# First layer's matmuls of two of seven groups split into high and low parts, from the sixth quad on

**Profile.** How to read it: one execution, slowest core, us unless ns; L and a number is a source line. 1 busy time by engine, 2 the same in 40 slices (tenths; PEclk the granted TensorE clock), 3 DMA queues, 4 the chain that set the end, 5 groups by cost and what they waited for, 6 DMA issues and landing times.

```text
span 1285.7 us, 20725 instructions
## 1 busy us (share of the span) xinstructions
PE 1253.3 (97%) x5482; PEld 935.4 (73%) x5482; DVE 1016.8 (79%) x2940; ACT 868.5 (68%) x2839; POOL 972.1 (76%) x843
## 2 busy tenths in 40 slices
PE   2999999999999999999999999999999999999999
PEld 1776777777787777777777777777778777777777
DVE  4888888888758888888856888888875888768983
ACT  3666777777647777777746777777754777657872
POOL 7778898888847888888856888888875888746640
PEclk9999999999999999999999999999999999999999
DMA  6423632223330233333212332222332122320200
GB/s 173 102 62 87 158 74 52 58 67 71 71 70 7 67 70 71 72 71 71 58 25 61 71 71 65 53 47 56 67 70 70 23 56 66 71 69 4 53 2 1
DMA packets 130302, 81.37 MB, mean 63 GB/s; under 512 B 91255, under 2 KB 98935, under 8 KB 130056
## 3 DMA queue, kind: packets, MB, share of 16 engines
q1 hardware_dynamic: 119794, 77.27, 25.1%
q0 software_dynamic: 10240, 2.64, 3.1%
q10 hardware_dynamic: 150, 0.12, 0.0%
HBM read 73.42 MB, written 3.94 MB: 60 GB/s over the span
## 4 chain that ended last, share of the span: by engine, by line
PE 89%; DVE 3%; POOL 2%; DMA 2%; ACT 2%; issue 1%; SPq 0%; ACTq 0%; DVEq 0%; POOLq 0%
PE x_ps L530 14%; PE y_dve L551 11%; PE y_dve L552 11%; PE y_act L551 10%; PE y_dve L553 10%; PE y_act L552 10%; PE y_act L553 10%; PE g_ps L582 5%; PE g_ps L568 3%; POOL e L450 2%; DVE partial L833 1%; ACT scaled L686 1%; DMA rotated<-e_rows 1%; POOL partial L490 1%; PE x_ps L568 1%
## 5 line engine op out<-in xcount | busy, mean ns | idle before, releaser
L686 ACT ACTIVATE scaled<-y_act,ec 128x128 f32<-128x128 f32 x2556 | 731.9, 372 | 368.3 <-PE y_act L553 367.3
L833 DVE SCALAR_TENSOR_TENSOR partial<-y_dve,ec,partial 128x128 f32<-128x128 f32 x2544 | 698.9, 340 | 220.6 <-PE y_dve L553 202.6
L490 POOL TENSOR_TENSOR partial<-partial,scaled 128x512 f32<-128x512 f32 x383 | 496.6, 1297 | 102.3 <-ACT scaled L686 76.3
L450 POOL DMA_INDIRECT e<-in_table,ids_all x320 | 306.2, 957 | 56.7 <-issue 23.6
L551 PE MATMUL y_dve<-k1h,x1h 128*128 128x512 f32 x641 | 324.8, 507 | 3.3 <-DVE partial L833 2.2
L551 PE MATMUL y_act<-k1h,x1h 128*128 128x512 f32 x639 | 282.6, 442 | 1.4 <-issue 1.2
L552 PE MATMUL y_dve<-k1l,x1h 128*128 128x512 f32 x641 | 251.4, 392 | 0.0
L553 PE MATMUL y_dve<-k1h,x1l 128*128 128x512 f32 x641 | 250.2, 390 | 0.0
L552 PE MATMUL y_act<-k1l,x1h 128*128 128x512 f32 x639 | 249.9, 391 | 0.0
L553 PE MATMUL y_act<-k1h,x1l 128*128 128x512 f32 x639 | 249.1, 390 | 0.0
L490 POOL TENSOR_TENSOR partial<-scaled 128x512 f32<-128x512 f32 x128 | 165.5, 1293 | 108.9 <-ACT scaled L686 102.5
(11 more groups left out here) (140 smaller groups left out, 629.5 us busy)
## 6 DMA issues: line engine op xcount, KB each, us to landing
rotated<-e_rows SPq DMA_DIRECT2D x93, 560.0 KB
rotated<-e_rows SPq DMA_DIRECT2D x93, 80.0 KB
e<-in_table,ids_all POOLq DMA_INDIRECT x320, 6.5
ebd<-ec SPq DMA_DIRECT2D x256, 10.0 KB
G<-in_k_t SPq DMA_DIRECT2D x5, 512.0 KB, 5.6
k<-in_k_t SPq DMA_DIRECT2D x1, 2560.0 KB, 16.2
e_rows<-e SPq DMA_DIRECT2D x31, 80.0 KB, 2.4
e_rows<-e SPq DMA_DIRECT2D x31, 40.0 KB, 2.8
```

Of the source, the lines that this page charges most:

```text
L450: pool.indirect_dma_start(e[n % 3][:, g * D:(g + 1) * D], None, table, bass.IndirectOffsetOnAxis(ap=ids_all[:, n, g:g + 1], axis=0))\
L490: nc.gpsimd.tensor_tensor(into, first, scaled[:, i % RING, :], ALU.add).then_inc(sum_step, 1)
L686: ins = nc.scalar.activation(scaled[:, i % RING, k * P:(k + 1) * P], y_act[i % YA][:, k * P:(k + 1) * P], ACT.Copy, scale=ec[n % 4][:, j, ...
L833: nc.vector.scalar_tensor_tensor(out=into, in0=y_dve[i % YD][:, k * P:(k + 1) * P], scalar=ec[n % 4][:, j, m:m + 1], in1=into if c else su ...
```

**Starting point.**

- time, median of three: 1286.56 us
- the profiled execution's own time: 1287.45 us
- its span: 1285.7 us
- TensorE busy: 1253.3 us (97%)
- VectorE busy: 1016.8 us (79%)
- ScalarE busy: 868.5 us (68%)
- GpSimd busy: 972.1 us (76%)
- chain that ended last, TensorE's share: 89%
- granted TensorE clock: 1.00

**Computes.**

```python
x = x0                                   # (1024, 40, 16)
for k in (k0, k1, k2):                   # each (128, H, 40)
    x = jnp.einsum('bhd,bmd,ohm->bod', x, x0, k)
    outputs.append(jnp.sum(x, axis=-1))
z = jnp.concatenate(outputs, axis=1)     # (1024, 384)
h = jnp.concatenate([z, dense_ctx], axis=1)
h = relu(h @ W_top1 + b_top1); h = relu(h @ W_top2 + b_top2); y = h @ W_top3
```

**Patch.** From quad 5 on, the first two groups of layer 1 no longer run as one float32 matmul each: ScalarE copies their rows to a rounded high part, VectorE subtracts it to get the low part, in place, and TensorE runs three float32r matmuls. The weights of the two groups are split once, in block 4. The copy of the first rows and the pair products get other slots. The loads of the dense weights are issued one quad earlier, the low parts of the first half of z are written over z itself, and the splits of z, of the first dense weights (now in three pieces) and of the context are spread over quads 27 to 30.

```diff
-FRONT = {"first": (-24,), "pair": (-20, -13, -6, 2), "layer1": (1, 3, 5, 7, 8, 10, 11), "scalars": (17,),
-         "ec": (17,), "x1_high": (12,), "x1_low": (13,), "z1": (14,)}
+SPLIT_FROM, SPLIT_GROUPS = 5, PAIRS[0][1]
+FRONT = {"first": (-14,), "pair": (-12, -1, 2, 5), "layer1": (1, 3, 5, 7, 8, 10, 11), "scalars": (17,),
+         "ec": (17,), "x1_high": (12,), "x1_low": (13,), "z1": (14,), "rows_high": (-9,), "rows_low": (-6,)}
-FRONT_OF_4 = {**FRONT, "first": (-17,), "pair": (-15, -11, -6, 2)}
+FRONT_OF_4 = {**FRONT, "first": (-17,), "pair": (-15, -8, 0, 4)}
...
+                if n >= SPLIT_FROM and g < SPLIT_GROUPS:
+                    pe.wait_ge(k0l_ready, 1)
+                    pe.wait_ge(rows_low_ready, n - SPLIT_FROM + 1)
+                    nc.tensor.matmul(x1_ps[:], k0h[:, g, :], rows_high[:, g, :], start=(g == 0), stop=False)
+                    nc.tensor.matmul(x1_ps[:], k0l[:, g, :], rows_high[:, g, :], start=False, stop=False)
+                    nc.tensor.matmul(x1_ps[:], k0h[:, g, :], rows_low[n % 2][0:GP, g, :], start=False, stop=False)\
+                        .then_inc(l1_step, 1)
+                    return
                 nc.tensor.matmul(x1_ps[:, at:at + cols], k0s[:, g, :], rotated[n % 2][0:GP, g, at:at + cols],
...
+            def take_rows(v):      # ScalarE
+                act.wait_ge(pair_ready, len(PAIRS) * v + 1)
+                act.wait_ge(l1_step, GROUPS * (v - 1) + SPLIT_GROUPS)
+                nc.scalar.copy(rows_high[:], rotated[n % 2][0:GP, 0:SPLIT_GROUPS, :]).then_inc(rows_high_ready, 1)
...
+            def take_rows(v):      # VectorE
+                dve.wait_ge(rows_high_ready, n - SPLIT_FROM + 1)
+                nc.vector.tensor_tensor(rows_low[n % 2][0:GP, 0:SPLIT_GROUPS, :], rotated[n % 2][0:GP, 0:SPLIT_GROUPS, :],
+                                        rows_high[:].bitcast(F32), ALU.subtract).then_inc(rows_low_ready, 1)
...
-        SPLITS_AT = {(BLOCKS - 7, 4): 0, (BLOCKS - 7, 7): 1, (BLOCKS - 6, 4): 2, (BLOCKS - 4, 4): 3, (BLOCKS - 4, 8): 4,
-                     (BLOCKS - 3, 4): 5}
+        HIGHS_AT = {(BLOCKS - 20, 2): 0, (BLOCKS - 16, 2): 1, (BLOCKS - 12, 2): 2, (BLOCKS - 8, 2): 3, (BLOCKS - 8, 6): 4,
+                    (BLOCKS - 6, 0): 5, (BLOCKS - 6, 4): 6, (BLOCKS - 5, 2): 7}
+        LOWS_AT = {(BLOCKS - 20, 5): 0, (BLOCKS - 16, 5): 1, (BLOCKS - 12, 5): 2, (BLOCKS - 8, 5): 3, (BLOCKS - 8, 9): 4,
+                   (BLOCKS - 6, 3): 5, (BLOCKS - 6, 8): 6, (BLOCKS - 5, 6): 7}
...
-                if (b, a) == (BLOCKS - JB - 2, 0):
+                if (b, a) == (BLOCKS - 2 * JB, 0):
```

More of the change, by code:

```diff
@@ L150 @@
 for _name in FRONT:
-    for _v in range(1, len(UNITS)):
+    for _v in range(SPLIT_FROM + 1 if _name.startswith("rows") else 1, len(UNITS)):
         for _i in range(len(FRONT[_name])):
@@ L185, in cin_tower @@
         e = [sb(f"e{i}", [P, EACH * D]) for i in range(3)]
-        rotated_even = sb("rotated0", [P, GROUPS + 1, QC])
+        rotated_even, late_low = shared("rotated0", [P, GROUPS + 1, QC])
         rotated_odd, rotated_late = shared("rotated1", [P, GROUPS + 1, QC])
         rotated = [rotated_even, rotated_odd]
+        rows_low = [late_low, rotated_late]
+        rows_high = sb("rows_high", [GP, SPLIT_GROUPS, QC], F32R)
         k0s = sb("k0s", [GP, GROUPS, P])
+        k0h = sb("k0h", [GP, SPLIT_GROUPS, P], F32R)
+        k0l = sb("k0l", [GP, SPLIT_GROUPS, P], F32R)
         x1h = [sb(f"x1h{i}", [P, QC], F32R) for i in range(2)]
@@ L212, in cin_tower @@
         ident = sb("ident", [P, P])
-        z = [sb(f"z{i}", [P, B]) for i in range(3)]
+        z, z_low = zip(*(shared(f"z{i}", [P, B]) for i in range(3)))
         late = rotated[0][:].rearrange("p g c -> p (g c)")
@@ L226, in cin_tower @@
         b2s = sb("b2s", [P, F2])
-        rows_late = rotated_late[:].rearrange("p g c -> p (g c)")
         G_half = G_late[:, M1 * TB * BB:2 * M1 * TB * BB]
@@ L233, in pieces @@
             return [buffer[:, k * QC:(k + 1) * QC] for k in range(first, first + count)]
-        w1z_hi, w1z_lo = rows_late[:, 0:3 * H1], rows_late[:, 3 * H1:6 * H1]
+        w1z_hi, w1z_lo = pieces(G_half, 3, 3), pieces(late_low[:].rearrange("p g c -> p (g c)"), 0, 3)
         relu = [*pieces(rotated_odd[:].rearrange("p g c -> p (g c)"), 6, 2),
@@ L243, in cin_tower @@
         z_hi = [pieces(G_half, 0, 3), pieces(k1h, 5, 3)]
-        z_lo = [pieces(G_half, 3, 3), [*pieces(k1h, 8, 2), *pieces(k1l, 0, 1)]]
+        z_lo = [[z_low[i][:, half * QC:(half + 1) * QC] for i in range(3)] for half in range(2)]
         h_hi = {(half, 0): pieces(k1l, 1, F1) for half in range(2)}
@@ L268, in cin_tower @@
         ids_in, k0_in, k2_in, late_in = sem("ids_in"), sem("k0_in"), sem("k2_in"), sem("late_in")
-        ids_first_in = sem("ids_first_in")
+        ids_first_in, w1_in = sem("ids_first_in"), sem("w1_in")
         k1_in = [sem(f"k1_in{part}") for part in range(CHUNKS // 2)]
@@ L295, in cin_tower @@
         split_low, h_high, h_low = sem("split_low"), sem("h_high"), sem("h_low")
+        k0h_ready, k0l_ready, rows_high_ready, rows_low_ready = (
+            sem("k0h_ready"), sem("k0l_ready"), sem("rows_high_ready"), sem("rows_low_ready"))
         STORES, LOADS = 2, TURNS
@@ L330, in block_count @@
             return MC * (V_AT[b, ND[b] - 1] + 1)
-        LATE = 11 * 16
+        LATE = 10 * 16
         K1_PARTS = CHUNKS // 2
@@ L417, in _ @@
                     load(UNIT_OF_QUAD[n + 3])
+                if n == QUADS - 2:
+                    sp.wait_ge(l1_step, GROUPS * (len(UNITS) - 1))
+                    sp.dma_start(w1z, w1[0:3 * P, :].rearrange("(k p) n -> p k n", p=P)).then_inc(w1_in, 16)
+                    sp.dma_start(w2s, w2.rearrange("(k p) n -> p k n", p=P)).then_inc(late_in, 16)
+                    sp.wait_ge(context_cleared, 1)
+                    for rows in CONTEXT_ROWS:
+                        sp.dma_start(w1d[rows, :], w1[3 * P:3 * P + DC, :]).then_inc(late_in, 16)
+                        sp.dma_start(dense[rows, :], dense_t).then_inc(late_in, 16)
                 if n + 1 < QUADS:
@@ L425, in _ @@
                     sp.dma_start(b2s[:], b2).then_inc(late_in, 16)
[L426 to L432, removed]
             sp.wait_ge(mlp_out, len(JOBS))
@@ L435, in _ @@
             sp.wait_ge(out_done, 16)
-        SPLITS = [*((z[i][:, 0:QC], z_hi[0][i], z_lo[0][i]) for i in range(3)), (w1z_flat, w1z_hi, w1z_lo),
+        SPLITS = [*((z[i][:, 0:QC], z_hi[0][i], z_lo[0][i]) for i in range(3)),
+                  *((w1z[:, i, :], w1z_hi[i], w1z_lo[i]) for i in range(3)),
                   (w1d, w1d_split, None), (dense, dense_split, None), (w2_flat, w2_hi, w2_lo), (w3s[:], w3_hi, w3_lo),
                   *((z[i][:, QC:2 * QC], z_hi[1][i], z_lo[1][i]) for i in range(3))]
-        SPLIT_W1, SPLIT_CONTEXT, SPLIT_W2, SPLIT_W3, SPLIT_Z = 4, 6, 7, 8, 9
-        SPLITS_AT = {(BLOCKS - 7, 4): 0, (BLOCKS - 7, 7): 1, (BLOCKS - 6, 4): 2, (BLOCKS - 4, 4): 3, (BLOCKS - 4, 8): 4,
-                     (BLOCKS - 3, 4): 5}
+        SPLIT_CONTEXT, SPLIT_W2, SPLIT_W3, SPLIT_Z = 8, 9, 10, 11
+        HIGHS_AT = {(BLOCKS - 20, 2): 0, (BLOCKS - 16, 2): 1, (BLOCKS - 12, 2): 2, (BLOCKS - 8, 2): 3, (BLOCKS - 8, 6): 4,
+                    (BLOCKS - 6, 0): 5, (BLOCKS - 6, 4): 6, (BLOCKS - 5, 2): 7}
+        LOWS_AT = {(BLOCKS - 20, 5): 0, (BLOCKS - 16, 5): 1, (BLOCKS - 12, 5): 2, (BLOCKS - 8, 5): 3, (BLOCKS - 8, 9): 4,
+                   (BLOCKS - 6, 3): 5, (BLOCKS - 6, 8): 6, (BLOCKS - 5, 6): 7}
         @block.gpsimd
@@ L494, in _ @@
                     gather(2 + q // EACH, q % EACH)
-                if (b, a) == (BLOCKS - JB - 2, 0):
+                if (b, a) == (BLOCKS - 2 * JB, 0):
                     pool.wait_ge(l1_step, GROUPS * (len(UNITS) - 1))
+                    pool.wait_ge(scalars_turned, len(UNITS) - 1)
                     nc.gpsimd.memset(context, 0.0).then_inc(context_cleared, 1)
@@ L618, in dense_layer @@
                 if layer == 0:
-                    factors = [(w1z_hi[:, i * H1 + f * P:i * H1 + (f + 1) * P], w1z_lo[:, i * H1 + f * P:i * H1 + (f + 1) * P],
+                    factors = [(w1z_hi[i][:, f * P:(f + 1) * P], w1z_lo[i][:, f * P:(f + 1) * P],
                                 z_hi[half][i], z_lo[half][i]) for i in range(3)]
@@ L657, in copy_first @@
                 nc.scalar.copy(f_ps[0:GP, 0:cols], rotated[n % 2][0:GP, FIRST, at:at + cols]).then_inc(first_copied, 1)
+            def take_rows(v):
+                n, at, cols = UNITS[v]
+                act.wait_ge(pair_ready, len(PAIRS) * v + 1)
+                act.wait_ge(l1_step, GROUPS * (v - 1) + SPLIT_GROUPS)
+                nc.scalar.copy(rows_high[:], rotated[n % 2][0:GP, 0:SPLIT_GROUPS, :]).then_inc(rows_high_ready, 1)
             def take_scalars(v):
@@ L717, in split @@
                 if n == 3:
-                    act.wait_ge(l1_step, GROUPS * len(UNITS))
+                    act.wait_ge(w1_in, 16)
+                if n == 6:
                     act.wait_ge(late_in, LATE)
```

(33 more changed lines are left out.)

**Estimate beforehand.** The prediction took TensorE to bound the kernel wherever the change acts. It summed 1286.6 - 10.2 + 0.5 - 1.0 = 1275.9 us, with a range of 1273.0 to 1280.0 us.

**Outcome.** Faster: a run takes 1.0% less time than it did.

The changed kernel takes 1273.66 us (median of four, 1273.2 to 1273.92) against 1286.34 us before: 12.7 us less, a ratio of 0.9896 with a 95% interval of 0.9885 to 0.9908. The forecast was 1275.9 us, a gain of 10.7 us; the gain is 2 us larger, and its parts differ more from the forecast than their sum does. For this a quad is 40 chunks in the order in which TensorE runs them, so that from quad 2 on a stretch begins seven chunks ahead of the quad's own first. Plain quads are 5 to 27 without 8, 9, 16, 17, 24 and 25; within a kernel they agree to 0.1 us. From the start of the last chunk to the end it is 46.4 us in all six profiled executions.

What follows compares the result with a forecast made beforehand.

Steps and rivals of the forecast that it cites:

- A split group saves 0.19 us: Layer 1, 2 groups in 27 quads: three float32r matmuls take 0.68 us, one float32 group 0.87 us; gain 10.2 us.
- ScalarE's copy costs 0.5 us: In each of 27 quads a 1.06 us copy may hold a later A chunk up to 0.1 us; 0.5 us taken.
- VectorE stalls nothing: In each of 27 quads VectorE's added subtraction, about 1.2 us, causes no stall, as it has three banks.
- The spread splits give 1 us: Near the end, bunched splits cost TensorE waits such as 1.12 us; spreading them gives back about 1 us.
- The way to the other side: Copy, subtraction, later pair products hold banks: TensorE loses 0.5 us a quad, 13.5 us, about 1290 us; slower 0.06.

**Why the prediction was right in direction and too small.**

**The main cause.** The kernel is 12.7 us faster because TensorE, which sets the pace of every stretch that the change acts on, spends less time on layer 1 and waits less for other engines. The parts were measured by taking them away one after the other, and by the lengths of the traces' stretches. A quad is 32 samples; a plain quad is any but those in which layer 3 runs and the ones right behind them. With layer 1 whole again in float32, the quads were 6.8 us longer in sum, and with ScalarE's copy of the first rows and VectorE's pair products (the products of the rows with their rotated copies) also in their old slots another 2.4 us. What then remained of the change, its new end with the dense tower's operands split early and spread out, left 3.7 us under the kernel before. The three add up to 12.9 us: TensorE has 10.0 us less to do for layer 1, loses 3.2 us of that to ScalarE's copy of the split rows, and is spared 6.1 us of other waits.

**A split group saves 0.19 us: right.** The forecast was 0.87 us for a float32 matmul against 0.68 us for three of float32r. In the trace after, the three take 0.70 us from start to start, and in the quads where no copy holds TensorE up the split of two groups saves 0.36 to 0.38 us. With ScalarE's copy of the split rows cut in two halves, the split would be worth 6.8 + 3.2 = 10.0 us against the forecast 10.2.

**ScalarE's copy costs 0.5 us: too small.** The copy makes the high part of the split rows. The prediction named the mechanism (two banks for the chunks that ScalarE scales, a copy of 1.06 us, up to 0.1 us for the next but one of these chunks, 2.7 us at most) and then took 0.5 us without a reason. With the copy in two halves in two slots, each plain quad was 0.14 us shorter, 3.1 us over quads 4 to 29 and 3.2 us with the last two, more than the stated most. The wait was there in nearly every quad, and it costs more than the gap of 0.09 us that shows directly, as the next chunks also take up to 0.02 us longer each.

**VectorE stalls nothing: right for the new work.** Its subtraction took 1.43 us on average, not 1.2 us, but with three banks no wait of TensorE for it appears, and with ScalarE's copy in halves a plain quad was shorter by all that the split saves, 0.37 us.

**The spread splits give 1 us: the step that failed.** The whole end is worth 3.7 us, and with the splits alone put back into their late slots the last two quads were 2.75 us longer again. The prediction took one listed wait of 1.12 us for the whole. The trace of the kernel before had more to show. Between 1200 and 1233 us four waits are listed, these three and the one of 1.12 us, 2.4 us together:

```profile
1206.76 0.50 PE L551 MATMUL y_dve<-k1h,x1h 128*128 128x512 f32 x1 [0.44 <-DVE partial L833]
...
1219.88 0.50 PE L551 MATMUL y_act<-k1h,x1h 128*128 128x512 f32 x1 [0.25 <-ACT scaled L686]
...
1225.54 0.50 PE L551 MATMUL y_dve<-k1h,x1h 128*128 128x512 f32 x1 [0.60 <-DVE partial L833]
```

And each of these listed waits is less than what is lost: a matmul's modelled 0.39 us reach 0.16 us past the next one's usual start, 0.23 us on, and the first matmul after a wait is followed 0.33 us later, not 0.23. Summed from the distances between starts, what is over 0.23 us at these waits and one unlisted one is 3.6 us. Ahead of three of the four stands a VectorE subtraction that started while a GpSimd sum ran and ended 0.55 to 1.08 us after the last sum it met (1.65 us for a shape that took 0.68 us in the changed kernel, 2.27 us for one that took 1.22 us where it started ahead of a sum).

**The new slots: not in the sum.** The prediction looked at them only as a risk, and took it that in the kernel before TensorE's matmuls start back to back and the other engines wait for it. The slots gave 2.4 us. At four starts of layer 3 TensorE waited for copies that ScalarE made late, and 0.7 us of that went; in the plain quads TensorE lost about 0.07 us each where VectorE ran two pair products close together, and 1.4 us of that went.

**The way to the other side**, a loss of 0.5 us a quad to ScalarE's copy, the subtraction and the moved pair products, did not happen; the only stall found of these, ScalarE's, is 0.14 us.

In sum the prediction had 10.2 - 0.5 + 1.0 = 10.7 us, and the runs 10.0 - 3.2 + 2.4 + 3.7 = 12.9 us. That the total came near is luck: ScalarE's copy cost 2.7 us more than forecast, the end gave 2.7 us more, and the slots' 2.4 us are about what was missing.

**What to carry to other kernels.**

Where TensorE paces a kernel, price a change by the distances between starts of its matmuls, and sum the excess over the usual distance. The listed idle time is not that sum: in the last blocks 2.4 us were listed and 3.6 us lost, at the starts of layer 3 1.1 us were listed and 0.7 us won back, and the loss to ScalarE's copy was not listed at all. Before a copy is put on an engine with two banks, work out how long the banks let it fall behind; two copies of half the size in two slots can be free where one is not. A VectorE subtraction of two SBUF tensors next to GpSimd sums has no fixed price (0.68 or 1.65 us for the same shape), so where it falls among the sums has to be read from a trace.

**What was not expected of the hardware.**

The lengths of the early quads differ between executions by more than several parts of this change: quads 0 to 3 took 148.4 to 154.7 us in the profiled ones. In the longest, that of the changed kernel with the dense splits put back into their late slots, TensorE waited 3.69 us for a pair product, for which VectorE had itself waited 3.80 us until its rows' load landed, and the matmuls behind that wait ran slow:

```profile
55.76 2.07 PE L551 MATMUL x_ps<-rotated,k0s 120*128 120x512 f32 x2 [3.69 <-DVE rotated L834]
56.84 1.42 PE L572 MATMUL y_dve<-k1h,x1h 128*128 128x512 f32 x1
58.05 0.63 PE L573 MATMUL y_dve<-k1l,x1h 128*128 128x512 f32 x1
58.48 0.63 PE L574 MATMUL y_dve<-k1h,x1l 128*128 128x512 f32 x1
```

From 58.05 to 58.48 us are 0.43 us between two matmuls that elsewhere follow each other after 0.23. Windows of the trace (busy us and count of PE, PEld, DVE, ACT and POOL, then the granted clock, DMA share and GB/s) show the clock, in that kernel

```profile
32.00:76.00 44.00, 39.81 (x151) 28.20 (x150) 31.84 (x87) 24.39 (x88) 31.50 (x29) 0.92 0.49 109
56.00:60.00 4.00, 4.00 (x8) 2.16 (x8) 4.00 (x10) 0.00 (x0) 3.17 (x3) 0.50 0.34 35
```

and in the changed kernel, where that wait is listed with 0.7 us:

```profile
32.00:76.00 44.00, 42.85 (x174) 31.12 (x172) 37.09 (x105) 29.52 (x105) 36.70 (x33) 1.00 0.44 102
```

So right behind the wait TensorE ran at a granted clock of 0.50, the lower of its levels, 1.2 GHz, and the stretch from 32 to 76 us has 0.92 in the mean. The kernel with layer 1 whole, where the same wait is 2.6 us, also fell to 0.50 behind it (0.96 over the stretch); in the four others it is at most 0.8 us and the granted clock stayed at 1.00. That the load's lateness sets all of this was read from the traces and not tried by a run. The runs' times go with it: beside the experiments the kernel before took 1286.2 to 1288.1 us where the mean granted clock of the run was 1.0, 1288.5 to 1290.5 us at 0.999 and 1291.9 to 1292.2 us at 0.997. This is why the parts of the change had to be read quad by quad.
